# A graph network's layer norm of x: from GpSimd, beside the one-hot tables, to ScalarE and VectorE behind them

## The chip, the core and the metric

The program runs on one core of one Trainium2 chip. The metric is the device time of one execution, in microseconds (us). The engines are TensorE (PE in the profile, its weight loads PEld), VectorE (DVE), ScalarE (ACT), GpSimd (POOL) and SyncE (SP, here only a queue of DMAs). They run their own instruction streams and meet at semaphores.

## What is computed

The reference, cut to the parts that matter: a two-layer graph network on a layer-normed x, then a mixture of experts.

```python
def _layernorm(x, axis=-1, eps=1e-05):
    m = jnp.mean(x, axis=axis, keepdims=True)
    v = jnp.var(x, axis=axis, keepdims=True)
    return (x - m) / jnp.sqrt(v + eps)
...
        agg = jax.ops.segment_sum(h[src], dst, num_segments=n_nodes)
        return (1.0 + eps) * h + agg
...
        h = _gin_agg(x, src, dst, eps1, n)
        h = jax.nn.relu(h @ W1a + b1a)
        h = jax.nn.relu(h @ W1b + b1b)
        h = _gin_agg(h, src, dst, eps2, n)
        h = jax.nn.relu(h @ W2a + b2a)
        out = h @ W2b + b2b
...
    x = x + _L0_gnn_ref(_layernorm(x, axis=-1), edge_index, ...)
    x = x + _L0_ffn_ref(_layernorm(x, axis=-1)[None], ...)[0]
```

x is 3125 x 256 in float32 (25 tiles of 128 nodes), and there are 53125 edges, sorted by target. The expert part at the end takes the two best of eight experts for each node.

## The kernel before

**The matrix.** The sum over edges is done as a product with a dense matrix A of edge counts (source node by target node), which the kernel builds first. The edges stand in chunks of 128. A chunk and a tile of 16 targets (DT) that it touches make an *item*; there are 616 of them with padding, in 88 groups of seven (IG = 7). For each group VectorE writes two one-hot tables by comparing the edges' numbers with a row of column numbers: `pick_s` (7 x 128, the source within its tile) and `pick_m` (7 x 400, source tile and target), both by line 983 in `onehot_group`. Four buffers of each (TB = 4) rotate. TensorE multiplies the two for each item (line 698) into one of eight PSUM banks, one bank for a tile of 16 targets, and reads the group's bank numbers into its registers ahead of it. ScalarE copies each finished pair of banks to a `strip` in SBUF (line 573) and clears the pair for its next use (line 559); it has cleared four pairs ahead of the loop. SyncE writes the strips to HBM, `a_d` (line 362), and behind the last it loads A back for the product, in groups of five source tiles by 512 targets, into a ring of three (`load_group`, line 351).

**x.** x is loaded at the start into `xp_f[:, t, 1, :]`. VectorE takes the statistics of the 25 tiles (`bn_stats`, line 974), works out the reciprocal of the deviation for all of them in short operations (`rstd_of`, lines 957 to 970, with one square root on ScalarE, line 549) and a bias (line 977). All of this stands ahead of the first one-hot table in VectorE's stream. GpSimd then does three operations on each tile: it norms it in place (line 457), rounds it to float32r in `xp[:, t, 0, :]` (line 462), and takes what the rounding left, `xp[:, t, 1, :]` (line 466). Two pieces make the product accurate.

**The product.** `sums(0, b, q)` on TensorE (line 716) multiplies ring group q by the two pieces of five tiles of x. The diagonal of A gets 1 + eps and is split too: `diag` on VectorE does this in three short operations for each tile that lies on the diagonal of the group (lines 1011, 1013, 1014), in the ring, and TensorE waits for it. For b = 0 the four diagonal tiles all lie in q = 0. Ahead of the first `sums` TensorE waits for all strips (`evac`), for all 25 tiles of x (`xp_made`) and for the weights. From there on the two layers and the experts follow, which the change does not touch.

The order of all work is that of the code: each engine's stream is written out by hand, and nothing is scheduled.

```python
            pe.wait_ge(evac, ATILES // 2)
            pe.wait_ge(xp_made, TILES)
            pe.wait_ge(weights_in, 16 * NWEIGHTS)
            for q in range(QG):
                sums(0, 0, q)
```

Of the kernel before, what the change touches and what calls it, by code (L numbers as in the profile page):

```python
# [5 lines left out]
F32 = mybir.dt.float32  # L6
# [20 lines left out]
def gnn_moe_kernel(nc, x, src, dst, W1a, b1a, W1b, b1b, W2a, b2a, W2b, b2b, eps1, eps2,  # L27
# [40 lines left out]
    with ExitStack() as ctx:  # L68
# [358 lines left out]
        def _(pool):  # L427
# [25 lines left out]
            pool.affine_select(out=before[:, :], in_=ones[:, :], compare_op=ALU.is_gt, fill=0.0,  # L453
                               base=0, pattern=[[1, P]], channel_multiplier=-1).then_inc(consts, 1)

            def norm(t):
                pool.tensor_scalar(xp_f[:, t, 1, :], xp_f[:, t, 1, :], ln[:, 4, t:t + 1], ln[:, 5, t:t + 1],  # L457
                                   ALU.mult, ALU.add).then_inc(xn_made, 1)

            def round_x(t):  # L460
                pool.wait_ge(xn_made, t + 1)
                pool.tensor_copy(xp[:, t, 0, :], xp_f[:, t, 1, :]).then_inc(xn_hi, 1)

            def split_x(t):
                pool.wait_ge(xn_hi, t + 1)
                pool.tensor_tensor(xp[:, t, 1, :], xp_f[:, t, 1, :], xp[:, t, 0, :].bitcast(F32), ALU.subtract).then_inc(xp_made, 1)


            pool.wait_ge(rstd_made, 1)
            for t in range(TILES + 2):  # L470
                if t < TILES:
                    norm(t)
                if 1 <= t <= TILES:
                    round_x(t - 1)
                if t >= 2:
                    split_x(t - 2)

            for t in range(DIRECT, FULL):
                j = staged_slot(t) % 2
                pool.wait_ge(g_lo, t + 1)  # L480
# [56 lines left out]
        def _(act):  # L537
# [7 lines left out]
                              dst[CFULL * P:CFULL * P + 1].rearrange("(p e) -> p e", p=1)).then_inc(edges_in, 16)  # L545
            act.wait_ge(cols_made, 3)
            act.copy(src_low[:, :, :], twice(psum[:, 2048:2048 + IPAD])).then_inc(cols_read, 1)
            act.wait_ge(var_made, 1)
            act.activation(ln[:, 1, :], ln[:, 0, :], ACT.Sqrt).then_inc(root_made, 1)


            end_of = [act.alloc_register(f"end_of{k}") for k in range(4)]
            end = act.alloc_register("end")
# [4 lines left out]
            def clear(p):  # L558
                act.copy(pair(p), zero[:, :].rearrange("p (a b) -> p a b", a=1).to_broadcast([P, 2, MC])).then_inc(bank_free, 1)  # L559
# [5 lines left out]
            for p in range(ATILES // 2):  # L565
                if p % 4 == 0:
                    act.load(end_of, ends[0:1, p:p + 4])
                s, c = 2 * p // (SW // DT), 2 * p % (SW // DT)
                if c == 0 and s >= 2:
                    act.wait_ge(strip_put[s - 2], 16 * QG)  # L570
                act.reg_alu(end, end_of[p % 4], 1, ALU.max)
                act.wait_ge(items_done, act.snap(end, min_val=1, max_val=IPAD))
                act.copy(strip[:, s % 2, :, c * DT:(c + 2) * DT].rearrange("p s (t d) -> p t s d", t=2),  # L573
                         pair(p).rearrange("p t (s d) -> p t s d", d=DT)).then_inc(evac, 1)
                if p + NB // 2 < ATILES // 2:
                    act.wait_ge(evac, p + 1)
                    clear(p)

            def take_sums(b):
                act.wait_ge(ring_used, group_of(0, b, QG))  # L580
# [83 lines left out]
        def _(pe):  # L664
# [36 lines left out]
            def sums(L, b, q):  # L701

                g, w, pieces = group_of(L, b, q), width(b), (xp, gp)[L]
                F = (KD, KH)[L]
                base = ((b % 2) * KD, (b % 2) * 4)[L]
                pe.wait_ge(ring_in[g % 3], 16 * (g // 3 + 1))
                if diag_of(b, q):
                    pe.wait_ge(diag_made, diag_upto[L, b, q])
                for s in range(q * SG, q * SG + SG):
                    mine = s in tiles_of(b)  # L710
                    for k in range(2):
                        for f in range(F):
                            last = s == TILES - 1 and k == 1
                            to, of = bank[base + f], pieces[:, s, k, f * P:f * P + P]
                            moving = (ring[:, g % 3, :, s % SG, :] if w == BW * P else ring[:, g % 3, 0, s % SG, 0:P])
                            mm = pe.matmul(to[:, 0:w], of, moving, start=(s == 0 and k == 0), stop=last and not mine)  # L716
                            if mine:
                                j = s - b * BW
                                mm = pe.matmul(to[:, j * P:j * P + P], of, diag_lo[:, (L * BLKS + b) % 2, j, :], start=False, stop=last)  # L719
                mm.then_inc(ring_used, 1)  # L720
# [25 lines left out]
                    mm.then_inc(down, 1)  # L746

            pe.wait_ge(evac, ATILES // 2)
            pe.wait_ge(xp_made, TILES)
            pe.wait_ge(weights_in, 16 * NWEIGHTS)  # L750
            for q in range(QG):
                sums(0, 0, q)
            for b in range(BLKS):
                L, nb = after(0, b)

# [133 lines left out]
        def _(v):  # L889
            made = [0]  # L890

            def then(ins):
                made[0] += 1
                ins.then_inc(dve, 1)
                v.wait_ge(dve, made[0])
# [57 lines left out]
            def rstd_of(lo, hi, roots, n_roots, made_sem):  # L953
                veps, root, rec, quo, rstd = (ln[:, k, lo:hi] for k in range(5))
                mean, half_gap = mv[:, lo:hi, 0], mv[:, lo:hi, 1]
                st = [stats[:, lo:hi, k] for k in range(6)]
                v.tensor_tensor(mean, st[1], st[4], ALU.add)
                v.tensor_tensor(half_gap, st[1], st[4], ALU.subtract)
                then(v.tensor_tensor(veps, st[2], st[5], ALU.add))
                v.tensor_scalar(mean, mean, 0.5, None, ALU.mult)  # L960
                then(v.tensor_scalar(half_gap, half_gap, 0.5, None, ALU.mult))
                v.tensor_scalar(veps, veps, 1.0 / D, LN_EPS, ALU.mult, ALU.add)
                then(v.tensor_tensor(half_gap, half_gap, half_gap, ALU.mult))
                v.tensor_tensor(veps, veps, half_gap, ALU.add).then_inc(made_sem, 1)
                v.wait_ge(roots, n_roots)
                then(v.reciprocal(rec, root))
                then(v.tensor_tensor(quo, veps, rec, ALU.mult))
                then(v.tensor_tensor(quo, quo, root, ALU.add))
                then(v.tensor_scalar(quo, quo, 0.5, None, ALU.mult))
                then(v.reciprocal(rstd, quo))  # L970

            v.wait_ge(x_in, 32)
            for t in range(TILES):
                ins = v.bn_stats(stats[:, t, :], xp_f[:, t, 1, :])
            then(ins)
            rstd_of(0, TILES, root_made, 1, var_made)
            v.scalar_tensor_tensor(out=ln[:, 5, :], in0=mv[:, :, 0], scalar=-1.0, in1=ln[:, 4, :], op0=ALU.mult,  # L977
                                   op1=ALU.mult).then_inc(rstd_made, 1)

            def onehot_group(i, h):  # L980

                def tables(to, of, n):
# [12 lines left out]
            with v.Fori(1, IGROUPS // TB) as n:  # L995
                for h in range(TB):
                    v.wait_ge(items_done, n * (TB * IG) + (h - TB + 1) * IG)
                    onehot_group(n * (TB * IG) + h * IG, h)

            v.wait_ge(weights_in, 16 * NWEIGHTS)  # L1000
            then(v.tensor_scalar(scale[:, :], scale[:, :], 1.0, None, ALU.add))

            def diag(L, b, q):

# [17 lines left out]
                    hi, lo = ((gp[:, t, k, :] for k in range(2)) if n is None else (g_st[:, n % 2, k, :] for k in range(2)))  # L1022
                    v.tensor_tensor(lo, bank[4 + j], hi.bitcast(F32), ALU.subtract).then_inc(g_lo, 1)  # L1023

            for q in range(QG):
                diag(0, 0, q)
            diag(0, 1, 0)
            for b in range(BLKS):
# [202 lines left out]
```

## Time and profile before

| | us |
|---|---|
| median of 3 runs | 1298.69 |
| lowest, highest | 1296.4, 1300.04 |
| the profiled execution, its own time | 1293.5 |
| its span in the trace | 1291.6 |
| PE busy | 1109.4 |
| DVE busy | 448.9 |
| ACT busy | 331.6 |
| POOL busy | 313.8 |

The profiled execution took 1293.5 us, of which the trace spans 1291.6, and it is 5.2 us below the median of the runs. Busy times are sums over the whole span; TensorE is busy for 86% of it, but only for about half of the first 250 us, where the one-hot tables are made.

### The profile page before, as it was taken

What the parts mean: (1) busy time and instruction counts of PE and PEld (TensorE: products, weight loads), DVE (VectorE), ACT (ScalarE), POOL (GpSimd) and SP (SyncE); (2) the same over time, 40 slices, a digit from 0 to 9 for tenths busy, and PEclk for the clock granted to TensorE, in tenths of its full rate; (3) what the DMA queues carried; (4) which work ended last, traced back from release to release, by engine and by line L of the source; (5) the groups of instructions that cost most, each with busy time, mean ns of one, the idle gap of its engine ahead of it and who ended that gap; (6) DMA issues with size and microseconds to landing.
All of it is one profiled execution on the core that took longest, in us unless ns stands there. A gap on an engine that the chain in (4) does not pass through costs nothing.

```text
span 1291.6 us, 17846 instructions
## 1 busy us (share of the span) xinstructions
PE 1109.4 (86%) x5370; PEld 823.5 (64%) x5371; DVE 448.9 (35%) x1080; ACT 331.6 (26%) x619; POOL 313.8 (24%) x227
## 2 busy tenths in 40 slices
PE   3666566459999999999999999999999916999996
PEld 0233222246566565656687888888888816999995
DVE  7999999411010101010103122222112252333331
ACT  1677777601111111111110000000010002433432
POOL 1999970000000000000004020202012031444443
PEclk9898999869999999999999999999999957999999
DMA  7244445566232342422476353434442192344442
GB/s 219 81 179 184 186 181 203 225 228 209 82 122 88 116 141 103 171 84 74 161 281 227 102 189 102 155 103 150 147 144 83 38 344 65 64 74 69 68 69 31
DMA packets 83058, 178.95 MB, mean 139 GB/s; under 512 B 13282, under 2 KB 52139, under 8 KB 82885
## 3 DMA queue, kind: packets, MB, share of 16 engines
q1 hardware_dynamic: 70422, 159.73, 35.8%
q0 software_dynamic: 12144, 18.61, 6.9%
q8 instruction: 29, 0.48, 0.2%
q14 instruction: 16, 0.13, 0.0%
q10 hardware_dynamic: 447, 0.00, 0.0%
HBM read 114.37 MB, written 64.61 MB: 139 GB/s over the span
## 4 chain that ended last, share of the span: by engine, by line
PE 74%; DVE 8%; DMA 6%; issue 5%; SPq 3%; ACT 2%; DVEq 0%; POOL 0%; POOLq 0%; ACTq 0%
PE psum L716 34%; PE psum L735 7%; PE psum L853 6%; PE psum L864 6%; PE psum L745 6%; PE psum L698 5%; DVE pick_m L983 4%; PE psum L782 3%; PE psum L727 3%; DMA out_dram<-yb,dest_i 3%; DMA ring<-a_d 2%; DVE pick_s L983 2%; PE psum L719 1%; SPq L400 1%; ACT strip L573 1%
## 5 line engine op out<-in xcount | busy, mean ns | idle before, releaser
L716 PE MATMUL psum<-ring,gp 128*128 128x512 f32 (+1 forms) x1400 | 324.0, 382 | 3.0 <-DVE diag_lo L1014 1.9
L716 PEld LDWEIGHTS psum<-ring,gp 128*128 128x128 f32 x1400 | 247.1, 188 | 50.2 <-issue 2.8
L698 PE MATMUL psum<-pick_m,pick_s 128*128 128x400 f16 x616 | 134.1, 366 | 92.4 <-ACT psum L559 38.2
L716 PE MATMUL psum<-ring,xp 128*128 128x512 f32 (+1 forms) x700 | 175.0, 398 | 21.8 <-DVE diag_lo L1014 21.8
L698 PEld LDWEIGHTS psum<-pick_m,pick_s 128*128 128x128 f16 x616 | 63.9, 104 | 162.4 <-issue 139.5
L716 PEld LDWEIGHTS psum<-ring,xp 128*128 128x128 f32 x700 | 126.0, 191 | 55.7 <-issue 32.7
L983 DVE TENSOR_TENSOR pick_m<-key,col_h 128x2800 f16<-128x2800 f16 x88 | 152.9, 1737 | 0.0
L502 POOL DMA_INDIRECT rows_d<-rows,slot_i x50 | 49.5, 990 | 306.4 <-DVE slot_i L1110 292.9
L510 POOL DMA_INDIRECT out_dram<-yb,dest_i x54 | 85.9, 1590 | 141.4 <-DMA out_dram<-yb,dest_i 100.1
L481 POOL DMA_DIRECT2D g_d<-g_st x11 | 6.1, 558 | 449.8 <-DVE g_st L1023 449.7
L853 PEld LDWEIGHTS psum<-xbT,w_now 128*128 128x128 f32 x864 | 106.4, 194 | 4.9 <-ACT xbT L635 2.2
L853 PE MATMUL psum<-xbT,w_now 128*128 128x128 f32 x864 | 107.1, 278 | 1.4 <-DVE w_now L1179 0.9
L1011 DVE SCALAR_TENSOR_TENSOR diag_f<-ident,scale,ring 128x128 f32<-128x128 f32 x50 | 25.2, 504 | 228.5 <-DMA ring<-a_d 227.4
L864 PE MATMUL psum<-we,hbT 128*128 x432 | 102.1, 379 | 0.0
L573 ACT CAST strip<-psum 128x800 fp32r<-128x800 f32 x100 | 82.2, 824 | 51.7 <-PE psum L698 51.3
L457 POOL TENSOR_SCALAR xp_f<-xp_f,ln 128x256 f32<-128x256 f32 x25 | 83.3, 3331 | 28.7 <-DVE ln L977 28.7
L745 PE MATMUL psum<-w2a,h2T 128*128 128x512 f32 x200 | 88.2, 593 | 0.5 <-ACT h2T L587 0.5
L735 PE MATMUL psum<-hT,w1b 128*128 128x512 f32 (+1 forms) x224 | 87.2, 547 | 0.0
L559 ACT COPY psum<-zero 128x800 f32<-128x800 f32 x100 | 82.6, 828 | 3.0
L864 PEld LDWEIGHTS psum<-we,hbT 128*128 128x128 f32 x432 | 77.9, 190 | 8.4
L1023 DVE TENSOR_TENSOR gp<-psum,gp 128x512 fp32r<-128x512 f32 x14 | 9.7, 692 | 192.2 <-ACT gp L594 192.2
L645 ACT ACTIVATE hbT<-psum,b_c 128x128 f32<-128x128 f32 x216 | 61.6, 368 | 27.6 <-issue 25.9
(176 smaller groups left out, 935.8 us busy)
## 6 DMA issues: line engine op xcount, KB each, us to landing
ring<-a_d SPq DMA_DIRECT2D x60, 1280.0 KB, 5.7
a_d<-strip SPq DMA_DIRECT2D x60, 640.0 KB, 2.9
we<-in_L_ffn_W_dram SPq DMA_DIRECT2D x2, 4096.0 KB, 23.6
xb<-rows_d SPq DMA_DIRECT2D x54, 128.5 KB, 2.1
g_d<-g_st POOLq DMA_DIRECT2D x11, 512.0 KB, 3.0
ring<-a_d SPq DMA_DIRECT2D x10, 320.0 KB, 3.3
xp_f<-in_x_dram SPq DMA_DIRECT2D x1, 3072.0 KB
xs<-in_x_dram SPq DMA_DIRECT2D x1, 3072.0 KB
```

What stands on the lines that cost most here:

```text
L457: pool.tensor_scalar(xp_f[:, t, 1, :], xp_f[:, t, 1, :], ln[:, 4, t:t + 1], ln[:, 5, t:t + 1], ALU.mult, ALU.add).then_inc(xn_made, 1)
L510: pool.indirect_dma_start(out[:, :], bass.IndirectOffsetOnAxis(dest_i[:, u:u + 1], 0), yb[:, u, :], None, bounds_check=N - 1, oob_is_err=F ...
L559: act.copy(pair(p), zero[:, :].rearrange("p (a b) -> p a b", a=1).to_broadcast([P, 2, MC])).then_inc(bank_free, 1)
L573: act.copy(strip[:, s % 2, :, c * DT:(c + 2) * DT].rearrange("p s (t d) -> p t s d", t=2), pair(p).rearrange("p t (s d) -> p t s d", d=DT) ...
L645: act.activation(hbT[u][:, k, :], bank[u][:, k * P:k * P + P], ACT.Gelu, bias=b1_c[:, ds(e, 1), k:k + 1].rearrange("p e k -> p (e k)")).th ...
L698: pe.matmul(psum[:, ds(off, MC)], pick_s[h][:, k, :], pick_m[h][:, k, :], start=False, stop=False, skip_group_check=True).then_inc(items_d ...
L716: mm = pe.matmul(to[:, 0:w], of, moving, start=(s == 0 and k == 0), stop=last and not mine)
L735: mm = pe.matmul(bank[4 + m][:, 0:width(b)], w1b[:, k, m * P:m * P + P], hT[:, k, 0:width(b)], start=(k == 0), stop=(k == KH - 1))
L745: mm = pe.matmul(bank[4 + j], h2T[:, k, j * P:j * P + P], w2a[:, k, :], start=(k == 0), stop=(k == KH - 1))
L853: mm = pe.matmul(bank[u][:, q * P:q * P + P], w_now[u][:, k, q * P:q * P + P], xbT[:, k, :], start=(k == 0), stop=(k == KD - 1))
L864: mm = pe.matmul(bank[5 + u][:, 0:D], hbT[u][:, k, :], we2[:, ds(e, 1), k, :].rearrange("p e n -> p (e n)"), start=(k == 0), stop=(k == KH ...
L983: return v.tensor_tensor(to[h][:, :, :].rearrange("p k (c a) -> p k c a", a=2), of[:, ds(i, IG), :].rearrange("p k (c a) -> p k c a", c=1) ...
```

## The change

The statistics of x move on VectorE from ahead of the one-hot tables to behind them. The square root moves on ScalarE behind the last strip, and behind it ScalarE norms the 25 tiles. VectorE rounds and splits each tile (`parts_of_x`), 15 tiles ahead of the first `diag` and ten behind it. GpSimd does nothing on x. TensorE waits for five tiles of x ahead of each of the first five products in place of all 25 ahead of the first. IG stays at seven, and no size changes.

```diff
@@ gpsimd
-            pool.wait_ge(rstd_made, 1)
-            for t in range(TILES + 2):
-                if t < TILES:
-                    norm(t)
-                if 1 <= t <= TILES:
-                    round_x(t - 1)
-                if t >= 2:
-                    split_x(t - 2)
-
@@ scalar, ahead of the loop over the pairs of banks
-            act.wait_ge(var_made, 1)
-            act.activation(ln[:, 1, :], ln[:, 0, :], ACT.Sqrt).then_inc(root_made, 1)
-
@@ scalar, behind it
+            act.wait_ge(var_made, 1)
+            act.activation(ln[:, 1, :], ln[:, 0, :], ACT.Sqrt).then_inc(root_made, 1)
+            act.wait_ge(rstd_made, 1)
+            for t in range(TILES):
+                act.activation(xp_f[:, t, 1, :], xp_f[:, t, 1, :], ACT.Identity,
+                               bias=ln[:, 5, t:t + 1], scale=ln[:, 4, t:t + 1]).then_inc(xn_made, 1)
@@ tensor
-            pe.wait_ge(xp_made, TILES)
+            for q in range(QG):
+                pe.wait_ge(xp_made, (q + 1) * SG)
+                sums(0, 0, q)
             pe.wait_ge(weights_in, 16 * NWEIGHTS)
-            for q in range(QG):
-                sums(0, 0, q)
@@ vector: these lines move from ahead of the one-hot tables to behind them
+            v.wait_ge(x_in, 32)
+            for t in range(TILES):
+                ins = v.bn_stats(stats[:, t, :], xp_f[:, t, 1, :])
+            then(ins)
+            rstd_of(0, TILES, root_made, 1, var_made)
+            v.scalar_tensor_tensor(out=ln[:, 5, :], in0=mv[:, :, 0], scalar=-1.0, in1=ln[:, 4, :], op0=ALU.mult,
+                                   op1=ALU.mult).then_inc(rstd_made, 1)
@@ vector, new
+            def parts_of_x(ts):
+
+                for t in range(ts[0], ts[-1] + 2):
+                    if t in ts:
+                        v.wait_ge(xn_made, t + 1)
+                        v.tensor_copy(xp[:, t, 0, :], xp_f[:, t, 1, :]).then_inc(xn_hi, 1)
+                    if t - 1 in ts:
+                        v.wait_ge(xn_hi, t)
+                        v.tensor_tensor(xp[:, t - 1, 1, :], xp_f[:, t - 1, 1, :], xp[:, t - 1, 0, :].bitcast(F32),
+                                        ALU.subtract).then_inc(xp_made, 1)
...
-            for q in range(QG):
+            parts_of_x(range(0, 3 * SG))
+            diag(0, 0, 0)
+            parts_of_x(range(3 * SG, TILES))
+            for q in range(1, QG):
                 diag(0, 0, q)
             diag(0, 1, 0)
```

VectorE ahead of the first one-hot tables, before (src_low and key are the operands of the tables, stats, mv and ln belong to the norm of x; the short operations of `rstd_of` between are left out):

```order
L951 TENSOR_SCALAR key<-key_part 128x1232
L974 BN_STATS stats<-xp_f 128x6 x25
L957 TENSOR_TENSOR mv<-stats 128x25
...
L970 RECIPROCAL ln<-ln 128x25
L977 SCALAR_TENSOR_TENSOR ln<-mv,ln 128x25
L983 TENSOR_TENSOR pick_s<-src_low,col_h 128x896
L983 TENSOR_TENSOR pick_m<-key,col_h 128x2800
```

and the same place now, whose line numbers are those of the changed kernel:

```order
L932 TENSOR_TENSOR key_part<-key_part,psum 128x616
L933 TENSOR_SCALAR key<-key_part 128x1232
L957 TENSOR_TENSOR pick_s<-src_low,col_h 128x896
L957 TENSOR_TENSOR pick_m<-key,col_h 128x2800
L957 TENSOR_TENSOR pick_s<-src_low,col_h 128x896
```

The 39 instructions of the norm no longer stand between `key` and the first `pick_s`.

ScalarE now, from its last strip to the first copy of the first layer's sums:

```order
L546 ISA
L548 CAST strip<-psum 128x2x25x16
L555 ACT_TABLE_LOAD
L555 ACTIVATE ln<-ln 128x25
L558 ACTIVATE xp_f<-xp_f,ln 128x256 x25
L564 COPY aT<-psum 128x512 x2
```

The table load, the square root and 25 norms are what is new there; before, `aT` followed the strip at once.

VectorE now, from the end of the loop that makes the tables to the first tiles of x:

```order
L969 COMPARE_AND_BRANCH
L977 BN_STATS stats<-xp_f 128x6 x25
...
L980 SCALAR_TENSOR_TENSOR ln<-mv,ln 128x25
L984 TENSOR_SCALAR scale<-scale 128x2
L991 CAST xp<-xp_f 128x256 x2
L994 TENSOR_TENSOR xp<-xp_f,xp 128x256
```

15 such pairs stand ahead of the first diagonal operation (L1005 there) and ten behind it; before, the loop was followed by `scale` and the diagonal at once.

## Rows read from the trace of the kernel before

**Rows 1.** Page, part 2: busy tenths in 40 slices of 32.3 us

```profile
PE   3666566459999999999999999999999916999996
DVE  7999999411010101010103122222112252333331
POOL 1999970000000000000004020202012031444443
```

**Rows 2.** Timeline, 20 to 40 us: start, duration, engine, line, operation, idle before

```profile
23.52 8.26 DVE L974 BATCH_NORM_STATS2 stats<-xp_f 128x6 f32<-128x256 f32 x25
23.63 1.19 ACT L547 CAST src_low<-psum 128x1232 f16<-128x1232 f32 x1 [19.52 <-PE psum L682]
24.83 1.28 ACT L549 ACT_TABLE_LOAD   x1
32.87 0.19 DVE L964 TENSOR_TENSOR ln<-ln,mv 128x25 f32<-128x25 f32 x1
33.09 0.22 ACT L549 ACTIVATE ln<-ln 128x25 f32<-128x25 f32 x1 [6.98 <-DVE ln L964]
34.70 0.18 DVE L977 SCALAR_TENSOR_TENSOR ln<-mv,ln 128x25 f32<-128x25 f32 x1
34.80 0.62 DVE L983 TENSOR_TENSOR pick_s<-src_low,col_h 128x896 f16<-128x896 f16 x1
```

**Rows 3.** Timeline, 36 to 252 us: TensorE's and VectorE's groups, the last strips

```profile
37.09 6.57 PE L698 MATMUL psum<-pick_m,pick_s 128*128 128x400 f16 x21 [13.50 <-DVE pick_m L983]
...
227.21 1.35 PE L698 MATMUL psum<-pick_m,pick_s 128*128 128x400 f16 x7 [0.76 <-DVE pick_m L983]
229.33 1.35 PE L698 MATMUL psum<-pick_m,pick_s 128*128 128x400 f16 x7 [0.77 <-DVE pick_m L983]
230.90 0.83 ACT L559 COPY psum<-zero 128x800 f32<-128x800 f32 x1
232.09 1.36 PE L698 MATMUL psum<-pick_m,pick_s 128*128 128x400 f16 x7 [1.41 <-ACT psum L559]
239.56 1.61 DVE L983 TENSOR_TENSOR pick_m<-key,col_h 128x2800 f16<-128x2800 f16 x1
241.62 1.61 DVE L983 TENSOR_TENSOR pick_m<-key,col_h 128x2800 f16<-128x2800 f16 x1
249.34 2.28 ACT L573 CAST strip<-psum 128x800 fp32r<-128x800 f32 x3 [1.56 <-PE psum L698]
```

**Rows 4.** Windows of L983 (DVE), then L698: stretch, length, busy (count), clock, DMA share, GB/s

```profile
55.00:185.00 130.00, 130.00 (x108) 0.92 0.48 196
...
55.00:185.00 130.00, 80.58 (x374) 38.41 (x372) 0.92 0.48 196
190.00:250.00 60.00, 36.77 (x176) 17.70 (x175) 0.94 0.46 185
```

**Rows 5.** Waits, 30 to 250 us: who waited for whom, total us, times, longest

```profile
PE psum L698 <- ACT psum L559: 38.2, 33, 1.7
PE psum L698 <- DVE pick_m L983: 29.1, 18, 13.5
...
DVE pick_s L983 <- PE psum L698: 3.1, 4, 1.2
```

**Rows 6.** The chain of waits, 249 to 272 us: start, length, what

```profile
257.62 4.51 DMA a_d<-strip
...
262.20 5.66 DMA ring<-a_d
...
267.95 0.36 DVE diag_f L1011
...
271.97 0.77 PE psum L716
```

**Rows 7.** Timeline, 267 to 304 us: the idle time of VectorE, the first products

```profile
267.95 0.35 DVE L1011 SCALAR_TENSOR_TENSOR diag_f<-ident,scale,ring 128x128 f32<-128x128 f32 x1 [24.64 <-DMA ring<-a_d]
...
280.47 23.14 PE L716 MATMUL psum<-ring,xp 128*128 128x512 f32 x101
...
296.54 0.35 DVE L1011 SCALAR_TENSOR_TENSOR diag_f<-ident,scale,ring 128x128 f32<-128x128 f32 x1 [24.72 <-DMA ring<-a_d]
```

**Rows 8.** Groups by line, whole span: count, busy, mean ns of one

```profile
L1048 DVE TENSOR_TENSOR xs<-xs,psum 128x256 f32<-128x256 f32 x25 | 9.4, 418 | 78.6 <-PE psum L782 78.5
L1062 DVE TENSOR_SCALAR rows<-xs,mv,ln 128x256 f32<-128x256 f32 x25 | 8.7, 409 | 0.3
...
L635 ACT COPY xbT<-psum 128x256 f32<-128x256 f32 x54 | 20.1, 372 | 126.5 <-PE psum L842 126.5
L587 ACT ACTIVATE hT<-psum,b1a_c 128x512 f32<-128x512 f32 x24 | 16.5, 687 | 47.7 <-PE psum L727 47.7
```

**Rows 9.** Groups by line on GpSimd, 30 to 200 us

```profile
L457 POOL TENSOR_SCALAR xp_f<-xp_f,ln 128x256 f32<-128x256 f32 x25 | 83.3, 3331 | 28.7 <-DVE ln L977 28.7
L466 POOL TENSOR_TENSOR xp<-xp_f,xp 128x256 fp32r<-128x256 f32 x25 | 40.2, 1609 | 0.0
L462 POOL CAST xp<-xp_f 128x256 fp32r<-128x256 f32 x25 | 30.3, 1212 | 0.0
```

More of the change, by code:

```diff
@@ L454, in _ @@
                                base=0, pattern=[[1, P]], channel_multiplier=-1).then_inc(consts, 1)
[L456 to L466, printed above, removed]
-            pool.wait_ge(rstd_made, 1)
-            for t in range(TILES + 2):
-                if t < TILES:
-                    norm(t)
-                if 1 <= t <= TILES:
-                    round_x(t - 1)
-                if t >= 2:
-                    split_x(t - 2)
             for t in range(DIRECT, FULL):
@@ L970, in rstd_of @@
                 then(v.reciprocal(rstd, quo))
[L972 to L978, printed above, removed]
             def onehot_group(i, h):
```

## The prediction

> **What bounds the kernel now.** I read the busy tenths first [rows 1]. The change touches the first 280 us, some nine of the 40 slices. VectorE is full there for six, GpSimd works in the first six, and TensorE, full later, is only half busy. So the first stage is a pipeline, and the question is which link sets its pace; behind slice nine TensorE is the bound, and a shift of its start is passed on to the end.
>
> Next the timeline at the start of the stage [rows 2]. The operands of the tables are ready early: `key` ends at 23.60 (the statistics follow it at 23.52, overlapping), and ScalarE's copy of `src_low` ends at 23.63 + 1.19 = 24.82. The first table starts at 34.80. In the 10 us between, VectorE does the statistics of x and nothing waits for anything else. TensorE's first item follows at 37.09 [rows 3].
>
> Then the pace. Between 55 and 185 us, with GpSimd at work beside it, TensorE runs 374 items in 130 us, that is 7 x 130 / 374 = 2.43 us a group; between 190 and 250 us, with GpSimd idle, it runs 176 in 60 us, 2.39 us a group [rows 4]. VectorE's own pace is 108 tables, 54 groups, in 130 us, 2.41 us, beside GpSimd [rows 4], and 241.62 - 239.56 = 2.06 us alone [rows 3]. So VectorE gets 0.35 us faster when GpSimd stops, and TensorE 0.04. TensorE follows its own pace: between groups it reads its registers, and the smallest gap is 0.76 us, 227.21 to 229.33 being 2.12 us from group to group; longer ones come in between [rows 3]. The table of waits names ScalarE's clears for 38.2 us of TensorE's idle time [rows 5], but in the code a clear frees a pair of banks that is needed four pairs, some 25 items, later: the group at 232.09 comes 0.36 us behind the clear of 230.90 to 231.73 [rows 3], a name that the profile gives because it was the last event. VectorE on its side waited for TensorE four times, 3.1 us in all [rows 5].
>
> Last the end of the stage, in the chain of waits [rows 6] and on VectorE [rows 7]. The last strips end at 251.62, SyncE sends them until 257.62, they have landed at 262.2, the first ring group comes back at 267.9, four diagonals follow, and the first product starts at 271.97. VectorE's last table ends at 243.23, and it is idle for 24.64 us ahead of the first diagonal. ScalarE is idle from 251.62 on.
>
> **The change part by part.** *The statistics leave the front.* The first table can start when `src_low` is there, at about 24.9 in place of 34.80: **-9.9 us** for VectorE, and for TensorE's first item, if ScalarE's clears are there too. They are: the table load (1.28 us) and the square root leave as well, so the clears start at 24.9, and the first is done within 1 us, before the first pair of tables is (24.9 + 2.1 = 27.0).
>
> *GpSimd's 75 operations go.* They took 83.3 + 40.2 + 30.3 = 153.8 us [rows 9] beside the tables and behind no one. What they cost is what they took from VectorE. Rows bound the gain from both sides. At least nothing, since TensorE holds its own pace. At most, VectorE's 0.35 us in some 62 groups, 22 us; but TensorE's best pace is 2.12 us, and its pace with GpSimd idle is 2.39. I take the difference that TensorE itself shows, 0.04 us in 62 groups, 2.5 us, and round it down, since the stretches differ in length and clock: **-2 us**. The Trainium skill has a rule on this, in "SBUF — State Buffer", section "SBUF: two separate sides": VectorE and GpSimd share a pair of ports, held by one of them for a whole instruction. VectorE's paces agree with it, 2.41 against 2.06 us. What it would make of the time if VectorE were the bound is rival B.
>
> *The work on x behind the tables.* In the times of before: VectorE is free at 243.23. The statistics took from 23.52 to 33.06 up to the root, 9.54 us: 252.8. ScalarE's strips end at 251.62, its table load takes 1.28, so it is ready at 252.9, and the root is there at 253.15. From the root to the bias VectorE took 34.88 - 33.31 = 1.57 us: 254.7. A norm on ScalarE is not in the trace; the nearest are a copy of this size, 372 ns, and one with a bias at twice the size, 687 ns [rows 8]. I take 0.5, between them: the first tile comes to VectorE at 255.3. VectorE's rounding and splitting are bounded by operations of the same size: one scalar form at 409 ns and one of two tensors at 418 ns [rows 8], together 0.83 us a tile, and less where they overlap, as the statistics did (415 ns each, 8.26 us for 25, so 0.085 us less each). I take 0.65 us a tile. ScalarE at 0.5 to 0.69 keeps up with that about evenly.
> 15 tiles: 255.3 + 15 x 0.65 = 265.1, ahead of the ring's landing at 267.9, a margin of 2.8 us; at 0.83 us it is 267.8 and still not late. So the diagonals start with the ring as before, and this part costs **0 us**, covered by the idle 24.64 us. If that cover were gone, it would cost all of its 22 us.
> The other ten tiles follow the diagonals: 271.8 (just ahead of the first product) + 10 x 0.65 = 278.3, at 0.83 us 280.1. TensorE needs tiles 15 to 19 in its fourth product. 101 products took 23.14 us, 0.229 each [rows 7], so the first group's last four end at 281.4, two more groups of 20 take 9.2, and the fourth starts at 290.6: 10 us of margin. Next on VectorE is a diagonal at 296.54 [rows 7], well behind too. SyncE issues the same DMAs, and GpSimd has nothing to do between the sixth slice and the seventeenth [rows 1], so neither queue loses anything. TensorE's five waits in place of one cost nothing that shows.
>
> **The sum.** -9.9 - 2 + 0 = -11.9 us. From the profiled execution's 1293.5 that is 1281.6; that execution lies 5.2 below the median of 1298.7, so for the median of runs I forecast **1286.8 us**. What a measurement of this kernel can tell from no change is about 0.3%, 4 us.
>
> **Rivals.**
> *B, VectorE was the bound.* Then the tables at 2.06 us a group move TensorE up to what it can do, 2.12 us, with a longer gap at each fourth group, where its loop turns (229.33 to 232.09, 2.76 us [rows 3]): (3 x 2.12 + 2.76) / 4 = 2.28 us, against 2.43 in 62 groups, 9.3 us on top of the 9.9. 1298.7 - 19.2 = 1279.5. For it speaks that TensorE's and VectorE's paces beside GpSimd are so alike (2.43 and 2.41). Against it, TensorE held 2.39 when VectorE ran ahead. Chance 0.12.
> *C, x comes partly late.* ScalarE's norm or VectorE's pair takes over 0.84 us a tile, because the two hand each tile over by a semaphore. At 1.2 us: 15 x 1.2 = 18, 273.3 in place of 267.9, 5.4 lost, 1292.2. For it: the hand-over is not in the trace. Against it: the 0.83 already has no overlap in it. Chance 0.1.
> *D, slower.* The place is the same, the price that of the old engine: if rounding and splitting cost VectorE what they cost GpSimd, 1.61 + 1.21 = 2.82 us a tile [rows 9], 15 tiles end at 255.3 + 42.3 = 297.6, 29.7 behind the ring, and the sum is -11.9 + 29.7 = +17.8: 1316.5. It decides against the change from (267.9 + 11.9 - 255.3) / 15 = 1.63 us a tile. Against it speak VectorE's rows at this size. Chance 0.04.
> *E, the early start isn't kept.* TensorE's pace is set by something outside the three engines (its gaps are uneven), and it loses in the new place what it won, or the last strips and the ring do; within 4 us of no change, say 1298. Nothing in the rows speaks for it but those gaps. Chance 0.06.
>
> **How the numbers follow.** The forecast has what is left, 0.68. Its own range is from -7 to -14 us: the 9.9 less an uneven pace, or with the whole 2.5 and some more. The range reaches to B on one side and to C on the other, 1279 to 1294. Faster by over 0.3% (below 1294.8): the forecast, B and C, 0.90, less 0.02 for what scatters out of C: 0.88. The same: those 0.02 and all but 0.01 of E, 0.07. Slower: D and that 0.01, 0.05.
>
> **What would show it.** VectorE's first `pick_s` at 24.9 us, TensorE's first item at 27.2. Tables at 2.06 us from the start, with VectorE now waiting for TensorE often, in total some 25 us, where it waited 3.1 [rows 5]. TensorE's groups still at 2.4 us; 2.3 or less would be B. The last strips at about 239.7, the ring's first landing at 256.0, the first product at 260. VectorE should be idle ahead of its first diagonal by 2 to 5 us, with the ring as releaser; if the releaser there is ScalarE's norm, or no idle time stands there, it is C or D. The fourth product should not wait. It is wrong as a whole if the first product starts later than 268.

## The result, and the profile after

Four runs of the changed kernel have a median of 1285.82 us (1281.93 to 1287.73), four of the kernel before 1298.04 (1296.4 to 1300.04): a ratio of 0.9909, 95% interval 0.9888 to 0.9931, or 12.2 us less, from 9 to 14.5. The forecast was 1286.8.

The busy tenths of the changed kernel, the lines that answer to [rows 1], here in slices of 32.1 us:

```profile
PE   4665665389999999999999999999999917999996
DVE  6989889830101010010103222312112252333331
...
POOL 1000000000000000000004020202112031443443
```

GpSimd's nines of the first slices are gone. VectorE is no longer full there, though it has no less to do in all: it waits. TensorE's digits are about what they were.

The timeline of the changed kernel at the start of the stage (start, duration, engine, line, operation, idle before), to be held against [rows 2]:

```profile
23.70 1.19 ACT L525 CAST src_low<-psum 128x1232 f16<-128x1232 f32 x1 [19.58 <-PE psum L664]
24.98 3.10 ACT L534 COPY psum<-zero 128x800 f32<-128x800 f32 x4
24.98 0.62 DVE L957 TENSOR_TENSOR pick_s<-src_low,col_h 128x896 f16<-128x896 f16 x1 [1.31 <-ACT src_low L525]
25.53 1.61 DVE L957 TENSOR_TENSOR pick_m<-key,col_h 128x2800 f16<-128x2800 f16 x1
...
27.28 6.90 PE L680 MATMUL psum<-pick_m,pick_s 128*128 128x400 f16 x23 [3.62 <-DVE pick_m L957]
```

The first table starts at 24.98 in place of 34.80, released by `src_low`, and TensorE's first item at 27.28 in place of 37.09: 9.8 us.

TensorE's items, in the windows that answer to [rows 4] (stretch, length, busy and count of PE and of PEld, clock, DMA share, GB/s), and who waited for whom between 20 and 240 us, to be held against [rows 5]:

```profile
45.00:175.00 130.00, 81.37 (x371) 38.52 (x371) 0.91 0.48 194
180.00:240.00 60.00, 36.77 (x175) 17.65 (x175) 0.94 0.46 186
```

```profile
PE psum L680 <- ACT psum L534: 36.5, 34, 1.6
...
DVE pick_s L957 <- PE psum L680: 22.1, 32, 1.8
```

371 items in 130 us are 2.45 us a group, 175 in 60 us are 2.40: TensorE goes no faster than before. What VectorE won by GpSimd's leaving it spends waiting for TensorE, 22.1 us where it was 3.1.

Then the end of the stage, in the timeline of the changed kernel (the lines that answer to [rows 6, 7]):

```profile
232.89 8.26 DVE L977 BATCH_NORM_STATS2 stats<-xp_f 128x6 f32<-128x256 f32 x25
...
241.38 1.28 ACT L555 ACT_TABLE_LOAD   x1
...
242.68 0.22 ACT L555 ACTIVATE ln<-ln 128x25 f32<-128x25 f32 x1
...
244.50 12.39 ACT L558 ACTIVATE xp_f<-xp_f,ln 128x256 f32<-128x256 f32 x25 [1.60 <-DVE ln L980]
245.20 0.72 DVE L991 CAST xp<-xp_f 128x256 fp32r<-128x256 f32 x2 [0.66 <-ACT xp_f L558]
...
252.81 0.77 DVE L994 TENSOR_TENSOR xp<-xp_f,xp 128x256 fp32r<-128x256 f32 x2
...
257.71 0.35 DVE L1005 SCALAR_TENSOR_TENSOR diag_f<-ident,scale,ring 128x128 f32<-128x128 f32 x1 [4.14 <-DMA ring<-a_d]
...
261.73 0.77 PE L698 MATMUL psum<-ring,xp 128*128 128x512 f32 x1 [21.84 <-DVE diag_lo L1008]
```

A norm takes 12.39 / 25 = 0.50 us. 15 tiles take VectorE from 245.20 to 253.58, 0.56 us each, and then it is idle for 4.14 us until the ring lands. The first product starts at 261.73 in place of 271.97, 10.2 us earlier: 9.8 from the front, 0.4 from the pace.

The pace of one trace is not that exact. In the six traces that have TensorE's stream of the change and GpSimd idle beside it (the change, and five of the runs below), the last item ends between 239.24 and 241.82 us.

Yet the span is only 1291.6 - 1285.1 = 6.5 us shorter. The two traces keep their distance of 10.2 us to the end of the first layer and lose 3.8 in the second, by its 400th product. TensorE at the place where the layers meet, before and after, in windows (stretch, length, busy, granted clock, DMA share, GB/s), the kernel before first:

```profile
631.00:639.00 8.00, 8.00 (x31) 1.00 0.86 295
639.00:649.00 10.00, 8.91 (x56) 1.00 0.71 238
```

```profile
622.00:630.00 8.00, 7.97 (x37) 1.00 0.76 286
630.00:640.00 10.00, 8.23 (x39) 0.83 0.73 239
```

TensorE pauses for 1.09 us there in the trace of before and keeps its full clock of 2.4 GHz (granted 1.00, 0.45 us a product); it pauses for 1.81 us in that of after, and for a while behind the pause it has 1.2 GHz (0.74 us a product). Of the 3.8 us, 0.7 are the longer pause, 1.6 the fall behind it, and 1.5 a second fall around the 205th product. Is that the change's doing? The experiments speak against it.

### The profile page after: what moved, and what is told of

It is laid out like the page before. It is cut to its first block, busy times and chain, and to the rows that moved or that the text cites. A ratio compares the mean times of both kernels' runs of the same rounds, so it can differ in the third digit from the quotient of the medians.

```text
span 1285.1 us, 17850 instructions
## 1 busy us (share of the span) xinstructions
PE 1113.2 (87%) x5370; PEld 826.0 (64%) x5371; DVE 443.0 (34%) x1130; ACT 344.6 (27%) x644; POOL 162.6 (13%) x152
## 4 chain that ended last, share of the span: by engine, by line
PE 74%; DMA 7%; DVE 6%; issue 4%; ACT 4%; SPq 3%; DVEq 0%; POOL 0%; POOLq 0%; ACTq 0%
PE psum L698 34%; PE psum L717 7%; PE psum L835 6%; PE psum L846 6%; PE psum L727 6%; PE psum L680 5%; DVE pick_m L957 3%; PE psum L764 3%; PE psum L709 3%; DMA out_dram<-yb,dest_i 3%; ACT strip L548 2%; DMA ring<-a_d 2%; ACT psum L534 2%; PE psum L701 1%; SPq L400 1%
## 5 line engine op out<-in xcount | busy, mean ns | idle before, releaser
L698 PE MATMUL psum<-ring,gp 128*128 128x512 f32 (+1 forms) x1400 | 327.2, 385 | 3.6 <-DVE diag_lo L1008 1.8
L698 PEld LDWEIGHTS psum<-ring,gp 128*128 128x128 f32 x1400 | 249.1, 190 | 51.5 <-issue 2.7
L698 PE MATMUL psum<-ring,xp 128*128 128x512 f32 (+1 forms) x700 | 175.0, 398 | 21.8 <-DVE diag_lo L1008 21.8
L698 PEld LDWEIGHTS psum<-ring,xp 128*128 128x128 f32 x700 | 126.0, 191 | 55.7 <-issue 32.7
L957 DVE TENSOR_TENSOR pick_m<-key,col_h 128x2800 f16<-128x2800 f16 x88 | 141.7, 1611 | 0.0
L1005 DVE SCALAR_TENSOR_TENSOR diag_f<-ident,scale,ring 128x128 f32<-128x128 f32 x50 | 25.2, 505 | 204.0 <-DMA ring<-a_d 202.9
L717 PEld LDWEIGHTS psum<-hT,w1b 128*128 128x128 f32 x224 | 40.0, 190 | 43.5 <-issue 43.1
```

The costliest lines, as they stand in the source:

```text
L717: mm = pe.matmul(bank[4 + m][:, 0:width(b)], w1b[:, k, m * P:m * P + P], hT[:, k, 0:width(b)], start=(k == 0), stop=(k == KH - 1))
L957: return v.tensor_tensor(to[h][:, :, :].rearrange("p k (c a) -> p k c a", a=2), of[:, ds(i, IG), :].rearrange("p k (c a) -> p k c a", c=1) ...
```

## The experiments

Each ratio is to runs of the kernel before on the same chip. The diffs are against the changed kernel.

**The change once more**, without an edit.

> The change once more. The first product starts at 261.7 in the profile again, 10.2 us ahead of before. If the 3.9 us that the first profile lost at the start of the second layer belong to one execution (TensorE's lower clock there), this profile loses them elsewhere or not at all, its span being up to 1281; if they belong to the change, they stand at the same two places, at the first and the 205th product of the second layer.

1285.85 us, ratio 0.9921 (0.9903 to 0.9938), span 1284.4. The first product starts at 261.02, 10.95 us ahead of before, and 2.4 us of that are lost around the pause, which is 2.07 us long, with slow products behind it; at the 205th product nothing is lost. So one of the two falls comes again and the other doesn't.

**GpSimd's work leaves, the statistics stay in front.**

```diff
@@ vector: back ahead of onehot_group
+            v.wait_ge(x_in, 32)
+            for t in range(TILES):
+                ins = v.bn_stats(stats[:, t, :], xp_f[:, t, 1, :])
...
@@ scalar: back ahead of the loop over the pairs
+            act.wait_ge(var_made, 1)
+            act.activation(ln[:, 1, :], ln[:, 0, :], ACT.Sqrt).then_inc(root_made, 1)
```

> The statistics and the root stay ahead of the tables as before; only the work on the tiles goes from GpSimd to ScalarE and VectorE behind them. Forecast's theory: TensorE sets the pace, so the tables' stage gets at most 2 us shorter, as the profile of the change shows rather 0.4: ratio to before 0.998 to 1.0. Rival (VectorE was the bound, GpSimd took its ports): 9 us or more, ratio 0.993 or below.

1295.72 us against 1296.79, ratio 0.9994 (0.9982 to 1.0006). The contention with GpSimd was worth 0.8 us, give or take 1.6. The rival's 9 us are ruled out. Its profile also has a pause of 1.94 us between the layers and the fallen clock of 0.83 behind it, though nothing starts early in it. Of the 13 other traces of this study, eight have a pause of 1.77 us or more there and slow products behind it, and five (further down) one of 0.52 us and none; only the trace of before has 1.09. Its execution took 1293.5 us, less than any timed run of that kernel in this study (1294.17 to 1300.99). So it is most likely the trace of before that is not a typical one, and the loss is not the change's. Only one trace of that kernel was kept, so this is inferred; the medians agree, since they show a gain of 12.2 and 10.9 us, not 6.5.

**GpSimd busy beside the tables**, with the early start kept.

```diff
@@ gpsimd, with the waits left out
+            pool.wait_ge(cols_read, 2)
+            for t in range(TILES + 2):
+                if t < TILES:
+                    pool.tensor_scalar(xp_f[:, t, 0, :], xp_f[:, t, 1, :], row_of[:, 0:1], row_of[:, 0:1],
+                                       ALU.mult, ALU.add).then_inc(pool_s, 1)
+                if 1 <= t <= TILES:
+                    pool.tensor_copy(xp[:, t - 1, 0, :], xp_f[:, t - 1, 1, :]).then_inc(pool_s, 1)
+                if t >= 2:
+                    pool.tensor_tensor(xp[:, t - 2, 0, :], xp_f[:, t - 2, 1, :], xp[:, t - 2, 0, :].bitcast(F32),
+                                       ALU.subtract).then_inc(pool_s, 1)
```

> The change, and GpSimd does 75 operations of the old forms and sizes beside the tables, into the unused half of xp, so that VectorE gets the old contention; the result doesn't use them. Forecast's theory: VectorE's pick_m falls back to a mean of 1.74 us, and the time stays within 2 us of the change, some 1286 to 1288. Rival: all of the gain that came from the ports is lost, 1295.

1285.75 us, ratio 0.9911 (0.9895 to 0.9927), the same as the change. VectorE's and GpSimd's groups in its trace (count, busy, mean ns, idle before):

```profile
L972 DVE TENSOR_TENSOR pick_m<-key,col_h 128x2800 f16<-128x2800 f16 x88 | 152.7, 1735 | 0.0
```

```profile
L460 POOL TENSOR_SCALAR xp_f<-xp_f,row_of 128x256 f32<-128x256 f32 x25 | 83.4, 3337 | 18.8 <-ACT src_low L539 18.8
```

The contention is back in full (`pick_m` has a mean of 1735 ns, 1611 in the change), and the time shows no cost of it. The trace is less clean. Its first product comes 2.6 us later than the change's:

```profile
264.31 0.76 PE L713 MATMUL psum<-ring,xp 128*128 128x512 f32 x1 [21.78 <-DVE diag_lo L1023]
```

Its last item ends at 242.53, 0.7 us behind the latest of the six traces with GpSimd idle. By the second layer's first product 1.0 us of the delay is left (632.77 against 631.77), in part because the products run at 1.2 GHz for only 3.2 us behind the start, 6.8 in the change. So a cost of some 1 us in the stage itself is not ruled out. By the times, one of the two halves of the change carries the gain: start the tables early.

**The work on the tiles stays on GpSimd, behind the tables.**

```diff
@@ gpsimd: norm, round_x and split_x as in the kernel before, behind rstd_made
@@ vector
-            parts_of_x(range(0, 3 * SG))
             diag(0, 0, 0)
-            parts_of_x(range(3 * SG, TILES))
```

> The change, but GpSimd keeps its three operations on each tile, now behind the tables; the statistics are behind them too. Forecast's theory: the front still gains 9.8 us, and the price of a tile is GpSimd's alone, some 1.0 + 0.8 + 1.5 = 3.3 us or less, in order. The first product needs five tiles: 245 + 5 x 3.3 = 261.5, hardly late, but the fourth needs 20 and the fifth 25 (327), where the fifth stood at about 285 to 290, so some 40 us late: about 1325. If GpSimd were as good as the pair of ScalarE and VectorE once it has the ports for itself, the time would be that of the change, 1286.

1291.33 us, ratio 0.9959 (0.9947 to 0.9971): slower than the change by 5.5 us, and faster than before. I had it at 1325, a miss by the price. GpSimd's groups there, to be held against [rows 9]:

```profile
L466 POOL TENSOR_TENSOR xp<-xp_f,xp 128x256 fp32r<-128x256 f32 x25 | 18.1, 727 | 0.0
L457 POOL TENSOR_SCALAR xp_f<-xp_f,ln 128x256 f32<-128x256 f32 x25 | 14.4, 575 | 240.2 <-DVE ln L997 240.2
L462 POOL CAST xp<-xp_f 128x256 fp32r<-128x256 f32 x25 | 10.1, 402 | 0.0
```

GpSimd needs 0.575 + 0.402 + 0.727 = 1.70 us a tile, where it took 6.15 beside the tables: a norm takes 575 ns here and took 3331 there, and 3337 again when the busy GpSimd ran beside the tables. That agrees with the rule of the Trainium skill in "SBUF — State Buffer", section "SBUF: two separate sides", that the two share ports which one holds for a whole instruction; GpSimd lost by far the more, VectorE 126 ns of 1737 on a `pick_m`. Now VectorE pays too, since the diagonals meet GpSimd at work on the tiles (VectorE's groups between 255 and 275 us):

```profile
L1025 DVE TENSOR_TENSOR diag_lo<-diag_f,ring 128x128 fp32r<-128x128 f32 x4 | 3.3, 833 | 0.1
L1022 DVE SCALAR_TENSOR_TENSOR diag_f<-ident,scale,ring 128x128 f32<-128x128 f32 x4 | 3.1, 784 | 13.5 <-DMA ring<-a_d 13.4
L1024 DVE CAST ring<-diag_f 128x128 fp32r<-128x128 f32 x4 | 3.0, 748 | 0.1
```

`diag_f` takes 352 ns in the change, `ring` 227, `diag_lo` 292, so the four diagonals cost 6 us more, and the first product starts at 269.8.

**VectorE with a quarter of its work.** `pick_m` is made for the first four groups alone; A is not the graph's.

```diff
-                tables(pick_s, src_low, P)
-                tables(pick_m, key, MC).then_inc(onehots, 1)
+                ins = tables(pick_s, src_low, P)
+                if first:
+                    ins = tables(pick_m, key, MC)
+                ins.then_inc(onehots, 1)
```

> The change, but VectorE writes pick_m for the first four groups only and pick_s for all, so its work on a group falls from 2.06 us to about 0.5; the matrix A is then wrong, and its counts with it. Forecast's theory: TensorE's pace stays at 2.4 us a group, the last item ends at 239 to 240 in the trace, the time is that of the change within 0.3%. Rival (VectorE sets the pace): 2.2 us or less a group, 20 us gained.

1287.2 us, ratio 0.9932 (0.9913 to 0.9951), and the last item ends at 239.87, as in the change (239.89). Who waited for whom between 20 and 250 us:

```profile
DVE pick_s L957 <- PE psum L680: 145.5, 81, 3.6
```

VectorE waits 145.5 us, and TensorE doesn't go faster. VectorE is not the bound. Nor is ScalarE, whose name stands at TensorE's waits: its copies and clears are the same in the run of the registers below, where TensorE gets faster by an edit to its stream alone. So TensorE's own stream sets the pace of this stage.

**TensorE waits for all of x.**

```diff
-                pe.wait_ge(xp_made, (q + 1) * SG)
+                pe.wait_ge(xp_made, TILES)
```

> The change, but TensorE waits for all 25 tiles of x ahead of its first product. From the trace of the change, VectorE finishes the last tile at 267.08 and the first product starts at 261.73, so it should start at about 267.2, 5.5 us later, and the kernel should be 5.5 us slower than the change: 1291. If the wait is hidden (the products are paced by the ring), the time is that of the change, 1286.

1290.22 us, ratio 0.9949 (0.9928 to 0.9969). TensorE waits longer ahead of its first product:

```profile
PE psum L698 <- DVE xp L994: 27.3, 1, 27.3
```

That is 5.5 us more than the 21.84 of the change, and `xp` ends it, as expected. The first product starts at 269.12 and not at 267.2, since the last item of this trace also ended 1.9 us later. The waits for five tiles at a time are worth 4.4 us of the medians: without them, the ten tiles behind the diagonals would be on the path.

**TensorE's loop, longer.** Eight and 44 groups a turn in place of four.

```diff
-            with pe.Fori(0, IGROUPS // TB) as n:
-                for h in range(TB):
+            with pe.Fori(0, IGROUPS // 8) as n:
+                for h in range(8):
```

> The change, with TensorE's loop over groups unrolled to eight groups a turn (11 turns in place of 22); all other engines as they are. If TensorE's own stream sets the pace, of which the turn of its loop costs 0.43 us (2.55 in place of 2.12 us at every fourth group), 11 turns fewer give 4.7 us: ratio to before 0.988. If another engine sets it, nothing changes: 0.992.

> The same with 44 groups a turn (2 turns). If the turn costs 0.43 us each: 20 fewer, 8.6 us, ratio 0.985. If a longer body brings its own cost (TensorE's instructions have to be fetched all the same), less than with eight, or a loss.

1278.79 us, ratio 0.9862 (0.9842 to 0.9881), and 1278.42, ratio 0.9864 (0.9844 to 0.9885). Both gain 7 us on the change, but not where I said: TensorE's last item ends at 238.22 and at 236.56, so 1.7 and 3.3 us ahead of the change, where 4.7 and 8.6 were expected. The last item of each, eight groups first:

```profile
236.86 1.35 PE L680 MATMUL psum<-pick_m,pick_s 128*128 128x400 f16 x7 [1.35 <-issue]
...
235.21 1.35 PE L680 MATMUL psum<-pick_m,pick_s 128*128 128x400 f16 x7 [1.36 <-issue]
```

The 1.7 us are less than the 2.6 us by which traces of one and the same stage differ. The rest of the gain is in the layers. Both end the first some 1.3 us sooner than their start promised: their first products run at 1.2 GHz for 4.3 and 3.7 us, the change's for 6.8. Then they pause for 0.52 us only and keep their clock. The pause is short because the first of the two DMAs of GpSimd, for which ScalarE waits there (see the next run), lands 5.6 and 5.9 us after its issue, against 7.4 to 8.0 us in the eight traces with the long pause. Why it is quicker stays open, and so does whether the 7 us belong to the loop.

**The sums first.** The pause between the layers is TensorE's wait for `aT`, which stands on ScalarE behind two tiles that wait for GpSimd's DMAs.

```diff
+                if b < BLKS - 1:
+                    take_sums(b)
...
+                if b == BLKS - 2:
+                    round_g(b, (0, 1))
+                    take_sums(b + 1)
+                    round_g(b, (2, 3))
```

> The change, and at the end of the first layer ScalarE copies the last block's sums (aT) ahead of the two rounded tiles that wait for GpSimd's DMAs to free g_st; nothing else. In the profiles, TensorE waits there for aT, 1.8 to 2.1 us in the usual execution and 0.5 to 1.1 in a few, and where it is 1.8 or more its clock falls for the products behind it. If that wait brings the fall: the gap is 0.6 us or less in the profile, no fall at the first products of the second layer, 1.3 us of wait and about 1.6 to 3.5 us of clock gained, some 1282. If the fall has another cause: 1.3 us gained, 1284.5, and the fall stays.

1283.44 us, ratio 0.9882 (0.986 to 0.9904), 2.4 us less than the change's second median, and by the ratios, each to its own chip, 3.5 and 5 us less than its two sets. ScalarE and TensorE in the second trace of the change, and then here:

```profile
630.34 0.58 ACT L580 CAST g_st<-psum 128x512 fp32r<-128x512 f32 x1 [0.63 <-DMA g_d<-g_st]
...
630.82 0.44 ACT L564 COPY aT<-psum 128x128 f32<-128x128 f32 x2
...
631.32 0.50 PE L698 MATMUL psum<-ring,gp 128*128 128x512 f32 x1 [2.07 <-ACT aT L564]
```

```profile
631.46 0.43 ACT L564 COPY aT<-psum 128x128 f32<-128x128 f32 x2 [11.14 <-PE psum L709]
...
631.95 0.50 PE L706 MATMUL psum<-ring,gp 128*128 128x512 f32 x1 [0.52 <-ACT aT L564]
```

The pause is 0.52 us in place of 2.07, though GpSimd's first DMA takes 7.2 us here too, and the clock stays whole: the window behind it has 1.00 where the change had 0.83. With the eight long pauses that all had the fall and the six short ones that had none, this speaks for the wait as what brings the fall.

**More writes.** As many bytes again go to a spare tensor beside the strips.

```diff
+                    if s < STRIPS - 3:
+                        sp.dma_start(more_d[s * QG + q, :, :, :], w1b[:, :, 0:320]).then_inc(more_put, 16)
```

> The change, with as many bytes again written to a spare tensor in HBM beside the strips (50 more DMAs of 640 KB from SBUF). TensorE's groups followed each other by 2.12 us (2.55 at a loop turn) in the first eight groups, before the first strip was written, and by 2.4 us on average behind. If the writes slow its register reads, the pace goes from 2.43 to 2.6 us or more, and the last item from 239.9 to 255 or later; if not, it stays at 2.43.

One run, 1336.38 us; the last item ends at 290.36, 50 us later than in the change, and the pace over the whole stage is 3.01 us a group. In windows, TensorE's numbers stand first:

```profile
80.00:240.00 160.00, 105.72 (x356) 44.59 (x357) 108.50 (x102) 93.49 (x114) 0.00 (x0) 0.65 0.79 294
```

The granted clock is 0.65 here, and the typical group becomes 2.51 us of products at 1.2 GHz with a pause of 0.98 behind it, where the few groups at that clock in the trace of before were followed by the next after 2.3 us, without a pause. The clock is not what costs the time, though:

```profile
137.25 1.35 PE L686 MATMUL psum<-pick_m,pick_s 128*128 128x400 f16 x7 [2.02 <-ACT psum L540]
...
140.73 2.51 PE L686 MATMUL psum<-pick_m,pick_s 128*128 128x400 f16 x7 [2.12 <-issue]
...
144.22 2.51 PE L686 MATMUL psum<-pick_m,pick_s 128*128 128x400 f16 x7 [0.97 <-ACT psum L540]
```

The next group follows 3.48 us behind the one at full clock, and 3.49 us behind the one at 1.2 GHz. Over the 10th to the 79th group, the 18 at full clock are followed after 3.41 us on average, the 43 at 1.2 GHz after 3.16. So what slows the stage is TensorE's stream between the products. In this stage no wait of an engine is ended by a strip's DMA, so the buffers of the strips were free in time. The added DMAs read SBUF and write HBM, and which of the two slows the stream was not separated.

**The registers read ahead.** TensorE's 88 groups are written out, and a group's registers are read ahead of the items of the group before it.

```diff
+            load_items(0)
+            for g in range(IGROUPS):
+                reg, h = sets[g % 2], g % TB
+                if g + 1 < IGROUPS:
+                    load_items(g + 1)
...
+                pe.wait_ge(onehots, g + 1)
```

> The change, with TensorE's 88 groups written out (no loop) and the registers of a group read ahead of the items of the group before it, in two sets. If the gap between groups is the time that a read of the registers takes to come back, it is hidden now and the pace nears 1.36 us, until VectorE's 2.06 us is the bound: the stage gets 88 x 0.35 = 30 us shorter, 1255. If the gap is time in which TensorE's sequencer works (it can't run ahead), the pace stays at 2.38 us as with the loop of 44, and the time at 1278.

1263.16 us, ratio 0.9733 (0.9714 to 0.9752), 22.6 us less than the change. TensorE's items:

```profile
45.00:175.00 130.00, 84.19 (x405) 40.44 (x403) 0.95 0.51 206
```

405 items where the change ran 371, and the last item ends at 222.30, 17.6 us ahead of the change. Over the whole stage the pace is 2.22 us a group, against 2.43 in the change and 2.38 with the loop of 44: a little over half way to VectorE's 2.06. I had put the two outcomes at 1255 and 1278, and it is neither: the reading of the registers is a part of the gap, not all of it. Behind a group at full clock (10th to 79th) TensorE stands still for 1.07 us on average in the change, for 1.00 with the loop of 44 and for 0.86 here. Against the loop of 44, the nearest kernel, reading ahead is worth 15.3 us of the medians and 14.3 us at the last item. What holds the rest of the gap was not found. Some 5 of the 22.6 us lie behind this stage, where the pause between the layers is 0.52 us again.

**Both.** Registers ahead, and the sums first.

> The registers read ahead and the sums copied first, together. The profile with the registers read ahead had only 0.52 us of wait ahead of the second layer and no fall of the clock there, so the second edit can add only in executions where the wait is longer: 1261 to 1263. If the two gains add up in full (2.4 us), 1260.7.

1262.93 us, ratio 0.9728 (0.9712 to 0.9745): the same as the registers alone, as expected, since their pause was 0.52 us already, in the one trace of them.

## Why the prediction held, and where it missed

*The statistics leave the front, -9.9 us.* TensorE's first item came 9.8 us earlier. This is the gain of the change: with GpSimd kept busy it stays, without the early start the time is that of before.

*GpSimd's operations go, -2 us.* This term was most likely too big. The strips ended at 241.36 where the prediction had 239.7, the ring was there at 257.7 in place of 256.0 and the first product at 261.73 in place of 260: each late by the same 1.7 us, so the first product shows 0.4 us of this term. The run of that half alone shows 0.8 with an interval that holds zero (and just reaches 2), and putting the contention back costs nothing in the time. I took the difference of two stretches of TensorE's pace, 0.04 us a group, which is within what two such stretches differ by anyway (2.45 and 2.40 in the trace of the change, with GpSimd idle in both).

*The work on x, 0 us.* It is covered, with 4.14 us to spare where I had 2.8. The norm at 0.5 us was right, the pair at 0.65 too high: 0.56.

*The sum.* By medians -12.2 us, and -10.9 in the second set, against -11.9: the excess of 2 us on the second term is within the scatter. Set against the profiled execution, as the sum was, it fell short, -6.7 us: that execution had the short pause between the layers. I had noted that it lay 5.2 us below the median, and not asked where those 5 us were.

*Rival B* fell with the run of small tables. *Rival C* did not come, since the pair took 0.56 us. *Rival D* had its price from rows under contention: 2.82 us a tile for rounding and splitting on GpSimd are 1.13 alone. *Rival E*'s uneven gaps are real, but they moved along with the stage.

## What to carry to other kernels

A producer that looks fully busy need not be the bound: hold its pace against that of its consumer where the producer is disturbed and where it isn't, and read a duration under contention as that of the pair, not of the engine. Work at the head of a long pipeline costs its full length, and is free in a gap that another chain (here a DMA's round trip) leaves behind it. Before a profiled execution serves as the base of a sum, see whether it is a typical one, and where the pauses are that tip TensorE's clock.

## What the runs showed that I had not expected

TensorE's pace depends on the DMAs that run beside it. Just before the first strip is written, no DMA moves anything (windows of the change, TensorE's numbers first; clock, DMA share and GB/s last):

```profile
34.00:43.00 9.00, 5.48 (x31) 2.73 (x30) 9.00 (x9) 7.85 (x11) 0.00 (x0) 1.00 0.00 0
```

The groups start 2.53, 2.14, 2.15 and 2.12 us apart there, 2.24 on average with one turn of the loop among them, and the next, with the first strip's DMAs, 3.11. With the strips it is 2.43 over the stage, with twice the bytes 3.01. The Trainium skill says in "SBUF — State Buffer", section "SBUF: two separate sides", that compute operations and DMAs do not slow each other there; here the products keep their time at a given clock (1.36 us a group at the full one, with and without the added DMAs), and it is the stream between them that is slowed. The reads of the registers from SBUF stand there, and reading them ahead shortens the gap, so they are a candidate. That path itself was not measured.

A pause of 1.77 us or more ahead of the second layer came with a clock of 1.2 GHz behind it in eight traces, where one of 0.5 or 1.1 us never did. Taking the wait away was worth 2.4 us by the medians, 3.5 and 5 by the ratios.

A shift of TensorE's start is not passed on whole. How long the first products run at 1.2 GHz differs from trace to trace, from 3.2 to 6.8 us, and it is shorter in some of the late starts: waiting for all of x moved the first product by 7.4 us and the time by 4.4.
